# An adaptive-layer-norm style mixing and an MX-quantized feed-forward: x's first loads on two queues, an eviction moved, six unused products

## The chip, the cores and the metric

The kernel runs on one core of a Trainium2 chip. The metric is the time of one execution in device microseconds; the engines are TensorE (PE), VectorE (DVE), ScalarE (ACT), GpSimd (POOL) and SyncE (SP), and sixteen DMA engines move data for all of them.

## The reference, cut to what matters

x is 128 batches of 32 channels by 512, cond a 128 x 128 matrix. A small perceptron on cond gives attention weights over 8 experts; they mix the experts' 32 x 32 matrices into one matrix per batch. The batch's channels are mixed with it, and the result goes through a gated feed-forward whose three linear layers quantize both operands in groups of 32 values:

```
def mx_qdq(x):                       # groups of 32 along the last axis
    shared_exp = floor(log2(max(amax, tiny))) - bias
    xs = x / exp2(shared_exp)        # then rounded to 4 exponent and 3 mantissa bits
    ...
def mx_linear(x, w):
    return einsum('bsh,oh->bso', mx_qdq(x), mx_qdq(w))

h   = gelu(gelu(cond @ W0 + b0) @ W1 + b1)
att = softmax(h @ W2 + b2)                           # 128 x 8
agg_w = einsum('bk,koi->boi', att, weight);  agg_b = att @ bias_k
c   = einsum('boi,bih->boh', agg_w, x) + agg_b[:, :, None]
out = x + mx_linear(silu(mx_linear(c, w_gate)) * mx_linear(c, w_up), w_down)
```

w_gate and w_up are 1376 x 512, w_down is 512 x 1376.

## The kernel before, in words

**Tiles and units.** The 4096 rows (batch and channel) are 32 tiles of 128. Work is cut into units, each of which is quantized by the same pipeline (`UNITS`): w 0 to 5 are rows of gate and up weights, "x" is the first four mixed tiles together, d 0 to 3 are the down weights, and t 0 to 31 are the tiles (the hidden values, and with them the mixed rows of the tile four ahead). p counts the units; x is p = 6.

**The pipeline of a unit.** VectorE takes the maximum of each group (`maxima`, L710). ScalarE makes exponents and inverse scales from it (`scales(p)`, L503 and L508). GpSimd multiplies the values up (L322). ScalarE casts them to eight bits (`cast(p)`, L521, with a small scale tile at L525). VectorE scales them down to bf16 (`scale_down`, L748 or L752). The result is transposed, by a DMA that SyncE issues (`turn`, L381 for weights, L384 for down weights, L392 for tiles) or, for w 5 and x, on TensorE (`turn_rows`, L886), copied out by ScalarE and VectorE (`rows_out`, L567, L759). Each stage waits on a semaphore of the one before; buffers go round over three units.

**Mixing.** x comes in rounds of 16 batches, four tiles each. Round m lies in `X[:, m % 2]`, in four quarters of 32 partitions, each loaded by one DMA of 256 KB (`load_x`, L359). `mix(m)` (L862) makes 16 small products on 32 x 32 parts of the array for one round and waits for all four quarters and, in round 0, for the aggregated expert matrices. ScalarE evicts the four mixed tiles (`evict_mixed`, L562). `mix(1)` also waits for the four evictions of round 0. Rounds 2 and 3 are mixed in pairs of tiles between the feed-forward's first tiles (`mix_pair`, L875).

**The order.** There is no planner: every engine has a list written out by hand. SyncE loads weights 0 and 1, the experts, weights 2 to 5, x's rounds 0 and 1, down weights 0 and 1 (each once an earlier cast is done), then transposes w 0, w 1, loads down 2, transposes w 2, loads down 3, transposes w 3 and w 4, loads x's rounds 2 and 3, and goes on with the transposes of the down weights and tiles. ScalarE issues seven small loads at the start (L492 to L498), then runs gelu, the exponential for the attention, and `scales`, `cast`, evictions in turn. GpSimd's unit 1 waits for the attention's masks as well. On TensorE come the perceptron, the aggregation (L841 to L849), `mix(0)`, `mix(1)`, the turns of w 5 and x, then for each tile j three slices of gate and up products (`gate_up`, L911) and, some tiles behind, the down products (`down`, L929). The first tile's second slice waits for the transposes of w 3 and w 4; tile 4's first for the transpose of tile 0.

PSUM's eight banks are named G, U (three each), Y and CP. The expert matrices are made in U[0] and G[1] and copied out by `aggregated()` ahead of the first mixing. Mixed tiles of rounds 0 and 1 use G[1], U[1], G[2], U[2]; w 5 is turned into U[0] and U[1], x into G[2] and U[2]. So U[0] is free from the aggregation to w 5's turn, and G[1] from the last eviction of round 1 to the first tile's second slice.

Of the kernel before, what the change touches and what calls it, by code (L numbers as in the profile page):

```python
# [6 lines left out]
B, C, D = 128, 32, 512  # L7
BT = P // C
# [17 lines left out]
XRING = 2  # L26
# [33 lines left out]
def span(p):  # L60

    kind, n = UNITS[p]
    if kind == "w":
        return 0, (2 if n == 0 else 4) * XG
    if kind == "x":
        return 0, WG
    return 0 if with_c(p) else XG, XG + F // GROUP
# [12 lines left out]
def pool_count(p):  # L80
    return sum(len(pool_parts(i)) for i in range(p + 1))
# [10 lines left out]
def max_count(p):  # L92
    return sum(2 if with_c(i) else 1 for i in range(p + 1))
# [26 lines left out]
def mixings(m):  # L120

    return m + 1 if m < 2 else m - 1


def adaln_mx_ffn(nc, x, cond, W0, b0, W1, b1, W2, b2, cw, cb, wg, wu, wd, out):
# [5 lines left out]
    x_mix = x.rearrange("(m r c) i d -> m r i c d", r=BT, c=BT)  # L131
# [3 lines left out]
    with ExitStack() as ctx:  # L135
        def sb(name, shape, dt):
            return ctx.enter_context(nc.sbuf_tensor(name, shape, dt))

        def pb(name, shape, dt):
            return ctx.enter_context(nc.psum_tensor(name, shape, dt))  # L140

        def sem(name):
            return ctx.enter_context(nc.semaphore(name))


        X = sb("X", [P, XRING, BT, D], f32)
# [22 lines left out]
        identf = sb("identf", [P, P], f32)  # L169
# [29 lines left out]
        cwbd = sb("cwbd", [P, C // OQ, P], f32)  # L199
# [4 lines left out]
        G = [pb(f"G{n}", [P, 512], f32) for n in range(3)]  # L204
        U = [pb(f"U{n}", [P, 512], f32) for n in range(3)]
# [18 lines left out]
        x_in = [sem(f"x_in{n}") for n in range(BUNCHES)]  # L224
# [26 lines left out]
        def mixed(i):  # L251

            n = i % CRING
            if n < CRING // 2:
                return CX[:, n, :]
            n -= CRING // 2
            return stage[:, n // BUNCH, n % BUNCH * D:(n % BUNCH + 1) * D]
# [8 lines left out]
        def scaled(p, g0, g1):  # L266
            kind, n = UNITS[p]
            a, b = g0 * GROUP, g1 * GROUP
            if kind == "t":
                return S[:, n % 3, a:b]  # L270
            if kind == "x":
                return CX[:, 0:BUNCH, :].rearrange("p t d -> p (t d)")[:, a:b]
            if kind == "d":
                return stage[:, n, a:b]
            if n < STAGES:
                return stage[:, n, a:b]
            return flat[:, (n - STAGES) * WIDE + a:(n - STAGES) * WIDE + b]
# [7 lines left out]
        def upper(ap):  # L285
            return ap.bitcast(i16).rearrange("p (n two) -> p n two", two=2)[:, :, 1]
# [12 lines left out]
        def rescaled(p):  # L299
            if p < APART:  # L300
                return QT[:, :, :, :].rearrange("p n c q -> p (n c q)")[:, WIDE * p:WIDE * (p + 1)]
            return q16[:, p % 3, :]
# [7 lines left out]
        def head_scales(p, g0, g1):  # L310

            return (CP if p % 2 else G[0] if p < AT["d", 0] else Y)[:, g0:g1]
# [14 lines left out]
        def _(sp):  # L327
# [25 lines left out]
            def load_x(m):  # L353
                if 2 <= m - XRING < EARLY:
                    sp.wait_ge(pair_r, 2 * (m - XRING - 1))
                elif m >= XRING:
                    sp.wait_ge(mix_r, mixings(m - XRING))
                for r in range(BT):
                    sp.dma_start(X[C * r:C * (r + 1), m % XRING, :, :], x_mix[m, r, :, :, :]).then_inc(x_in[m], 16)  # L359

            def copy_x(m):
# [40 lines left out]
            load_rows(4)  # L402
            load_rows(5)
            load_x(0)
            load_x(1)
            load_down(0)
            load_down(1)
# [5 lines left out]
            turn(AT["w", 3])  # L413
            turn(AT["w", 4])
            load_x(2)
            load_x(3)
            turn(AT["d", 0])
# [73 lines left out]
        def _(act):  # L491
# [5 lines left out]
            act.dma_start(w2s[:, :], W2).then_inc(mlp_in[2], 16)  # L497
            act.dma_start(b2r[:, :], b2.unsqueeze(0)).then_inc(mlp_in[2], 16)  # L498

            def scales(p):  # L500
                g0, g1 = span(p)
                act.wait_ge(max_r, max_count(p))
                act.activation(ex[:, p % 3, g0:g1], upper(am[:, p % 2, g0:g1]), ACT.Relu, bias=ex_bias[:, 0:1],  # L503
                               scale=1.0 / 128).then_inc(ex_r, 1)
                act.wait_ge(ex_r, p + 1)
                if p >= 3:
                    act.wait_ge(up_pool, pool_count(p - 3))
                act.activation(inv[:, p % 3, g0:g1].bitcast(i32), ex[:, p % 3, g0:g1], ACT.Identity,  # L508
                               bias=inv_bias[:, 0:1], scale=-float(1 << 23)).then_inc(inv_r, 1)
                if p >= HEAD:  # L510
                    act.wait_ge(down_r, p - 2)
                    act.activation(sc[:, p % 3, g0:g1, :].bitcast(i16),
                                   ex[:, p % 3, g0:g1].unsqueeze(2).broadcast_to([P, g1 - g0, 2]),
                                   ACT.Identity, bias=sc_bias[:, 0:1], scale=128.0).then_inc(sc_r, 1)

            def cast(p):
                g0, g1 = span(p)
                act.wait_ge(up_pool, pool_count(p))
                if p >= 3:
                    act.wait_ge(down_r, p - 2)  # L520
                act.activation(q8[:, p % 3, g0 * GROUP:g1 * GROUP], scaled(p, g0, g1), ACT.Copy,  # L521
                               saturate=True).then_inc(cast_r, 1)
                if p >= 2:
                    act.wait_ge(down_r, p - 1)
                act.activation(head_scales(p, g0, g1).bitcast(i32), ex[:, p % 3, g0:g1], ACT.Identity,  # L525
                               bias=wide_bias[:, 0:1], scale=float(1 << 23)).then_inc(wide_r, 1)
# [7 lines left out]
            def gelu(n):  # L534
                act.wait_ge(mlp_pe, n + 2)
                act.activation((h0T, h1T)[n][:, :], MLP[n + 1][:, 0:P], ACT.Gelu).then_inc(mlp_act, 1)

            def exponentials():
                act.wait_ge(nmax_r, 1)
                act.activation(eatt[:, :], MLP[3][:, 0:K], ACT.Exp, bias=nmax[:, 0:1],  # L540
                               accum_out=esum[:, 0:1]).then_inc(exp_r, 1)
# [11 lines left out]
            def evict_mixed(i):  # L553
                m = i // BUNCH
                if 2 <= m < EARLY:
                    act.wait_ge(pair_r, i // 2 - 3)
                else:
                    act.wait_ge(mix_r, mixings(m))
                if i >= CRING + BUNCH:
                    act.wait_ge(up_pool, pool_count(AT["t", i - CRING - AHEAD]) - 1)  # L560
                bank = PAIR[i % 2] if 2 <= m < EARLY else MIXED[i % BUNCH]
                act.activation(mixed(i), bank[:, :], ACT.Identity, bias=abias[:, i:i + 1]).then_inc(c_r, 1)  # L562
# [22 lines left out]
            gelu(0)  # L585
            act.wait_ge(const_r, 4)
            scales(0)
            gelu(1)
            exponentials()
            scales(1)  # L590
            cast(0)
# [4 lines left out]
            aggregated()  # L596
            scales(4)
            cast(3)
            scales(5)
            for i in range(BUNCH):  # L600
                evict_mixed(i)
            cast(4)
            scales(6)
            cast(5)
# [215 lines left out]
        def _(pe):  # L820
# [32 lines left out]
            def mix(m):  # L853
                pe.wait_ge(x_in[m], 64)
                if m == 0:
                    pe.wait_ge(agg_r, 2)
                if m == 1:
                    pe.wait_ge(c_r, BUNCH)
                for c in range(BT):
                    for r in range(BT):  # L860
                        rows = slice(C * r, C * r + C)
                        last = pe.matmul(MIXED[r][C * c:C * c + C, :], aggT[rows, BT * m + c, :], X[rows, m % XRING, c, :],  # L862
                                         start=True, stop=True, tile_position=(C * r, C * c))
                last.then_inc(mix_r, 1)

            def mix_pair(n):
# [9 lines left out]
                                         start=True, stop=True, tile_position=(C * r, C * c))  # L876
                last.then_inc(pair_r, 1)

            def turn_rows(p):
                pe.wait_ge(ident16_r, 1)  # L880
                pe.wait_ge(c_r, 2 * BUNCH)
                pe.wait_ge(down_r, p + 1)
                for i in range(2):
                    for k in range(2 * DC):
                        o = 2 * D * i + k * P
                        last = pe.transpose(TURNED[ON_PE.index(p)][i][:, k * P:(k + 1) * P], rescaled(p)[:, o:o + P], ident16[:, :])  # L886
                    last.then_inc(rows_r, 1)
# [46 lines left out]
            aggregate()  # L934
            mix(0)
            mix(1)
            turn_rows(AT["w", 5])
            turn_rows(AT["x", 0])
            for j in range(TILES):
                for s in range(3):  # L940
# [38 lines left out]
```

## Time and profile before

| | us |
|---|---|
| median of 3 runs | 300.44 |
| lowest and highest | 296.51, 300.79 |
| the profiled execution | 297.9 |
| its span, first to last instruction | 295.8 |
| TensorE busy in it | 253.2 |
| VectorE busy in it | 247.6 |
| ScalarE busy in it | 198.7 |
| GpSimd busy in it | 162.4 |

All times of rows are microseconds from the span's start. A line of the timeline gives start, duration, engine, line, operation, output<-input with their sizes, how many instructions are merged, and in brackets how long the engine idled ahead of it and what released it. A queue entry (SPq, ACTq) is the issuing of a DMA, whose duration is that of the issue alone; the transfer's landing is told apart. Pieces of one merged queue line can include waits between them.

### The profile page before, as it was taken

How to read it: one execution, taken by the hardware profiler on the slowest of the kernel's cores; microseconds unless marked ns; L12 is line 12 of the kernel's file. 1: busy time of each engine (PE TensorE's matmuls, PEld its weight loads, DVE VectorE, ACT ScalarE, POOL GpSimd, SP SyncE). 2: the span in 40 equal slices, each digit the busy share in tenths (PEclk: the TensorE clock that was granted, in tenths of full speed). 3: DMA queues.
4: the chain of work that ended last, by engine and by line, in shares of the span. 5: the costliest groups of instructions: out<-in, count | busy, mean ns of one | idle time of the engine just before them, and what ended most of it. 6: DMA issues, size and time to landing. Idle time of an engine off the chain costs nothing.

```text
span 295.8 us, 4217 instructions
## 1 busy us (share of the span) xinstructions
PE 253.2 (86%) x1419; PEld 122.1 (41%) x1444; DVE 247.6 (84%) x280; ACT 198.7 (67%) x338; POOL 162.4 (55%) x104
## 2 busy tenths in 40 slices
PE   3452326599899999999999999999999999989995
PEld 2350023244344444443444344434443444444442
DVE  5799799779988888887888788878887888889892
ACT  3667899378766666668666866686668666666600
POOL 1798685344556666656466646664666466653300
PEclk9996555999999999999999999999999999999999
DMA  7999999997449799979798969796998688763367
GB/s 236 345 279 220 223 262 204 233 203 213 81 84 245 112 221 132 253 134 198 128 232 117 237 81 254 137 241 124 257 173 157 106 149 141 136 137 69 84 119 240
DMA packets 90574, 53.23 MB, mean 180 GB/s; under 512 B 77464, under 2 KB 77978, under 8 KB 90458
## 3 DMA queue, kind: packets, MB, share of 16 engines
q1 hardware_dynamic: 86516, 46.48, 70.3%
q0 software_dynamic: 3456, 6.29, 15.5%
q10 hardware_dynamic: 582, 0.20, 0.3%
q8 instruction: 11, 0.18, 0.3%
q14 instruction: 9, 0.07, 0.1%
HBM read 25.57 MB, written 14.68 MB: 136 GB/s over the span
## 4 chain that ended last, share of the span: by engine, by line
PE 57%; DMA 12%; DVE 10%; ACT 9%; issue 6%; SPq 4%; DVEq 0%; ACTq 0%
PE G L911 20%; PE U L911 19%; PE Y L929 9%; PE CP L929 6%; DMA QT<-q 6%; DVE am L710 5%; DMA X<-in_x_dram 5%; ACT CX L562 3%; DVE S L763 2%; PE U L929 2%; DVE q L752 2%; ACT S L581 2%; ACT stage L562 1%; SPq L335 1%; ACT q L521 1%
## 5 line engine op out<-in xcount | busy, mean ns | idle before, releaser
L911 PE MATMUL G<-wT,QT 128*128 128x512 bf16 (+1 forms) x329 | 116.0, 356 | 3.5 <-DMA QT<-q 2.4
L911 PE MATMUL U<-wT,QT 128*128 128x512 bf16 (+1 forms) x330 | 116.1, 356 | 0.7 <-issue 0.5
L322 POOL TENSOR_TENSOR S<-S,inv 128x1376 f32<-128x1376 f32 (+1 forms) x33 | 84.8, 2568 | 11.5 <-DVE q L725 10.0
L763 DVE TENSOR_TENSOR S<-S,U 128x512 f32<-128x512 f32 (+1 forms) x96 | 60.5, 632 | 33.7 <-ACT S L581 33.7
L581 ACT ACTIVATE S<-G 128x512 f32<-128x512 f32 (+1 forms) x96 | 52.8, 551 | 52.6 <-PE U L911 49.2
L710 DVE TENSOR_REDUCE am<-S 128x43 f32<-128x1376 f32 (+1 forms) x34 | 55.3, 1626 | 1.1
L532 ACT ACTIVATE q<-q 128x1888 bf16<-128x1888 fp8e4 (+1 forms) x33 | 56.1, 1703 | 0.0
L911 PEld LDWEIGHTS G<-wT,QT 128*128 128x128 bf16 x336 | 32.8, 98 | 43.6 <-DVE S L763 6.1
L911 PEld LDWEIGHTS U<-wT,QT 128*128 128x128 bf16 x336 | 32.8, 98 | 32.3
L322 POOL TENSOR_TENSOR S<-stage,inv 128x512 f32<-128x512 f32 x16 | 16.6, 1038 | 47.1 <-DVE q L725 47.1
L752 DVE TENSOR_TENSOR q<-q,sc 128x1888 bf16<-128x1888 bf16 (+2 forms) x34 | 37.5, 1106 | 0.1
L725 DVE TENSOR_SCALAR q<-S 128x1888 fp8e4<-128x1888 f32 (+1 forms) x32 | 35.3, 1103 | 0.1
L929 PE MATMUL CP<-wdT,QT 128*128 128x512 bf16 (+1 forms) x151 | 35.1, 379 | 0.2
L929 PE MATMUL Y<-wdT,QT 128*128 128x512 bf16 (+1 forms) x149 | 35.0, 379 | 0.3
L322 POOL TENSOR_TENSOR S<-CX,inv 128x512 f32<-128x512 f32 x12 | 12.5, 1041 | 39.3 <-DVE q L725 27.2
L322 POOL TENSOR_TENSOR stage<-stage,inv 128x1376 f32<-128x1376 f32 (+2 forms) x8 | 22.8, 2856 | 12.6 <-ACT inv L508 8.5
L710 DVE TENSOR_REDUCE am<-stage 128x16 f32<-128x512 f32 (+3 forms) x24 | 25.2, 1051 | 2.4 <-DMA stage<-in_L_ffn_w_up_dram 2.4
L503 ACT ACTIVATE ex<-am,ex_bias 128x59 int16<-128x59 int16 (+3 forms) x43 | 14.8, 343 | 18.6 <-DVE am L710 18.5
L929 PEld LDWEIGHTS CP<-wdT,QT 128*128 128x128 bf16 (+1 forms) x154 | 15.1, 98 | 16.4
L929 PEld LDWEIGHTS Y<-wdT,QT 128*128 128x128 bf16 (+1 forms) x154 | 15.1, 98 | 16.3
L468 POOL DMA_DIRECT2D out_dram<-yo x24 | 20.8, 868 | 0.0
L911 PE MATMUL U<-wT,XT 128*128 128x512 bf16 (+1 forms) x48 | 17.9, 378 | 1.6 <-DVE XT L759 1.4
(120 smaller groups left out, 241.0 us busy)
## 6 DMA issues: line engine op xcount, KB each, us to landing
X<-in_x_dram SPq DMA_DIRECT2D x32, 256.0 KB, 5.3
out_dram<-yo POOLq DMA_DIRECT2D x24, 256.0 KB, 4.3
stage<-in_L_ffn_w_down_dram SPq DMA_DIRECT2D x4, 688.0 KB, 11.6
yo<-in_x_dram SPq DMA_DIRECT2D x8, 256.0 KB, 3.6
out_dram<-yo SPq DMA_DIRECT2D x8, 256.0 KB, 2.5
stage<-in_L_ffn_w_gate_dram SPq DMA_DIRECT2D x3, 512.0 KB, 5.2
stage<-in_L_ffn_w_up_dram SPq DMA_DIRECT2D x3, 512.0 KB, 6.4
S<-in_L_ffn_w_gate_dram SPq DMA_DIRECT2D x1, 512.0 KB, 8.6
```

The costliest lines, as they stand in the source:

```text
L322: return eng.tensor_tensor(groups(scaled(p, g0, g1)), groups(values(p, g0, g1)), inv[:, p % 3, g0:g1].unsqueeze(2).broadcast_to([P, g1 - g ...
L468: pool.dma_start(out_rows[:, t:t + 1, :], yo[:, t % YRING:t % YRING + 1, :], accum_op=ALU.add).then_inc(added[t % YRING], 16)
L503: act.activation(ex[:, p % 3, g0:g1], upper(am[:, p % 2, g0:g1]), ACT.Relu, bias=ex_bias[:, 0:1], scale=1.0 / 128).then_inc(ex_r, 1)
L532: act.activation(q16[:, p % 3, a:b], q8[:, p % 3, a:b], ACT.Copy).then_inc(conv_r, 1)
L562: act.activation(mixed(i), bank[:, :], ACT.Identity, bias=abias[:, i:i + 1]).then_inc(c_r, 1)
L581: act.activation(hidden(t, s), G[s][:, 0:SLICES[s]], ACT.Silu).then_inc(silu_r, 1)
L710: dve.tensor_reduce(am[:, p % 2, g0:g1], groups(values(p, g0, g1)), AX.X, ALU.max, apply_absolute_value=True).then_inc(max_r, 1)
L725: dve.tensor_scalar(q8[:, p % 3, a:b], scaled(p, *span(p)), QMAX, -QMAX, ALU.min, ALU.max, saturate=False).then_inc(round_r, 1)
L752: dve.tensor_tensor(pairs(q16[:, p % 3, a:b]), pairs(src), sc[:, p % 3, g0:g1, :].unsqueeze(2).broadcast_to([P, g1 - g0, GROUP // 2, 2]), ...
L763: dve.tensor_tensor(hidden(t, s), hidden(t, s), U[s][:, 0:SLICES[s]], ALU.mult).then_inc(mul_r, 1)
L911: last = pe.matmul(bank[:, 0:w], xk, wT[:, m * DC + k, OFF[s]:OFF[s] + w], start=(k == 0), stop=(k == DC - 1))
L929: last = pe.matmul(summed(j)[:, :], QT[0:n, j % QRING, DC + c, :], wdT[0:n, c, :], start=(c == 0), stop=(c == FC - 1))
```

## The change

x's first two rounds are loaded half by SyncE (quarters 0 and 1, the lower 64 partitions) and half by ScalarE (quarters 2 and 3, the upper 64), which issues them behind its second gelu and ahead of the exponential. Rounds from 2 on are as before. ScalarE evicts round 0's four mixed tiles ahead of `scales(5)` and not behind it. TensorE makes four products into U[0] ahead of w 5's turn and two into G[1] ahead of x's turn: f32, 128 rows, 512 columns, from the identity and the expert tile, with no semaphore. Nobody reads them.

```diff
-                for r in range(BT):
+                for r in range(BT // 2 if m < XRING else BT):
                     sp.dma_start(X[C * r:C * (r + 1), m % XRING, :, :], x_mix[m, r, :, :, :]).then_inc(x_in[m], 16)
...
+            def load_upper_x(m):
+
+                for r in range(BT // 2, BT):
+                    act.dma_start(X[C * r:C * (r + 1), m, :, :], x_mix[m, r, :, :, :]).then_inc(x_in[m], 16)
...
             scales(0)
             gelu(1)
+            load_upper_x(0)
+            load_upper_x(1)
             exponentials()
             scales(1)
...
             scales(4)
             cast(3)
-            scales(5)
             for i in range(BUNCH):
                 evict_mixed(i)
+            scales(5)
             cast(4)
...
+            def warm_up(bank, n):
+
+                for i in range(n):
+                    pe.matmul(bank[:, :], identf[:, :], cwbd[:, 0:BT, :].rearrange("p o q -> p (o q)"), start=True, stop=True)
...
             mix(0)
             mix(1)
+            warm_up(U[0], 4)
             turn_rows(AT["w", 5])
+            warm_up(G[1], 2)
             turn_rows(AT["x", 0])
```

## Rows read from the trace of the kernel before

**Rows 1.** The page: busy shares of the engines, and TensorE's clock in 40 slices.
```profile
PE 253.2 (86%) x1419; PEld 122.1 (41%) x1444; DVE 247.6 (84%) x280; ACT 198.7 (67%) x338; POOL 162.4 (55%) x104
...
PEclk9996555999999999999999999999999999999999
```

**Rows 2.** Windows: stretch, length, each engine's busy time, granted clock, DMA share, GB/s.
```profile
20.00:30.00 10.00, 2.74 (x36) 0.82 (x35) 10.00 (x5) 7.88 (x13) 8.52 (x4) 0.72 1.08 205
...
8.00:20.00 12.00, 6.26 (x27) 5.59 (x27) 10.85 (x16) 8.04 (x14) 10.14 (x5) 1.00 1.05 350
...
78.00:290.00 212.00, 208.15 (x1120) 98.91 (x1140) 179.98 (x205) 141.65 (x242) 115.23 (x78) 1.00 0.82 158
```

**Rows 3.** The chain that ended last, 0 to 110 us: start, duration, what.
```profile
13.71 14.33 DMA X<-in_x_dram
...
50.02 3.23 DMA wT<-QT
...
56.46 1.82 issue
...
73.65 4.12 DMA QT<-q
```

**Rows 4.** Timeline of SyncE's queue, 11 to 56 us.
```profile
11.49 5.32 SPq L359 DMA_DIRECT2D X<-in_x_dram  x8
...
16.18 0.63 SPq L359 DMA_DIRECT2D X<-in_x_dram  x1
...
19.42 14.25 SPq L381 DMA_TRANSPOSE wT<-QT  x1
...
51.37 3.91 SPq L359 DMA_DIRECT2D X<-in_x_dram  x8
```

**Rows 5.** Issues in narrow windows (6.7, 10.9, 16.2 us): KB, us to landing.
```profile
stage<-in_L_ffn_w_up_dram SPq DMA_DIRECT2D x1, 512.0 KB, 6.2
...
S<-in_L_ffn_w_up_dram SPq DMA_DIRECT2D x1, 192.0 KB, 12.6
...
X<-in_x_dram SPq DMA_DIRECT2D x1, 256.0 KB, 17.7
```

**Rows 6.** Timeline of TensorE: the turns, and the first paired mixing.
```profile
41.05 1.86 PE L886 MATMUL U<-ident,q 128*128 128x128 bf16 x16 [5.09 <-DVE q L748]
45.18 1.01 PE L886 MATMUL G<-ident,q 128*128 128x128 bf16 x8 [2.26 <-DVE q L748]
...
58.28 0.58 PE L875 MATMUL Y<-X,aggT 32*32 32x512 f32 x1 [1.82 <-issue]
...
58.71 0.59 PE L875 MATMUL Y<-X,aggT 32*32 32x512 f32 x1
```

**Rows 7.** Timeline of ScalarE, its own DMA issues among it.
```profile
1.66 0.54 ACTq L494 DMA_DIRECT2D b0r<-in_L_cond_b_dram  x1
...
10.96 0.27 ACT L540 ACTIVATE eatt<-U,nmax 128x8 f32<-128x8 f32 x1 [0.60 <-DVE nmax L671]
...
28.56 0.35 ACT L503 ACTIVATE ex<-am,ex_bias 128x64 int16<-128x64 int16 x1 [1.10 <-DVE am L710]
...
30.28 0.69 ACT L562 ACTIVATE CX<-G,abias 128x512 f32<-128x512 f32 x1 [0.99 <-PE U L862]
...
35.69 1.89 ACT L521 ACTIVATE q<-S 128x2048 fp8e4<-128x2048 f32 x1
```

**Rows 8.** Timelines of VectorE and, in the last row, GpSimd.
```profile
13.19 2.28 DVE L710 TENSOR_REDUCE am<-stage 128x64 f32<-128x2048 f32 x1
...
32.73 2.29 DVE L710 TENSOR_REDUCE am<-CX 128x64 f32<-128x2048 f32 x1 [2.01 <-ACT CX L562]
...
55.93 0.69 DVE L763 TENSOR_TENSOR S<-S,U 128x512 f32<-128x512 f32 x1 [1.70 <-ACT S L581]
...
62.13 0.69 DVE L763 TENSOR_TENSOR S<-S,U 128x512 f32<-128x512 f32 x1 [1.43 <-ACT S L581]
...
29.37 3.64 POOL L322 TENSOR_TENSOR S<-S,inv 128x2048 f32<-128x2048 f32 x1 [0.20 <-ACT inv L508]
```

## The prediction

> **What bounds the kernel now.** I read the page's busy shares first. TensorE is busy for 86% of the span, VectorE for 84%; the slice row of the clock shows TensorE at about half its speed for four slices near the start and at full speed behind them [rows 1]. Next the windows: from 78 to 290 us TensorE is busy 208.15 of 212 us [rows 2]. That stretch is bound by TensorE, none of its code changes, and whatever this change does has to show as an earlier or later start of it. So the question is what sets the first 78 us.
>
> There the chain of waits names four things [rows 3]: x's first load (to 28.04 us), the last transpose into wT (to 53.25), a stall of 1.82 us ahead of the first paired mixing at 58.28, and the transpose of tile 0, which lets tile 4 begin at 77.9. The reader is to see that three of them are transfers. SyncE's queue explains them [rows 4]: it issues the 8 quarter loads of x from 11.49 to 16.81, reaches the first transpose at 19.42 and is held on it for 14.25 us, until 33.67, about when x's eighth quarter lands (16.18 + 17.7 = 33.9 [rows 5]). Everything behind it follows without a pause: the transposes to 51.33, then x's third round (the eight issues from 51.37 carry rounds 2 and 3; the paired mixing at 58.28 is the first to need round 2, which is the 1.82 us stall). And the transfers are slow just there: 350 GB/s from 8 to 20 us, while weights fill 128 partitions, 205 GB/s from 20 to 30 us, while quarters of x fill 32 each [rows 2].
>
> A second path runs beside it over the engines. VectorE is busy all of 20 to 30 us [rows 2] and waits 2.01 us for the first mixed tiles at 32.73, then 1.70 us at 55.93 and 1.43 us at 62.13 for silu results [rows 8]. These last two idle times are what VectorE can give back if the transfers come sooner, 3.1 us.
>
> **Part 1, x's upper half on ScalarE's queue.** SyncE loses 4 of 8 issues, 4 x 0.67 = 2.7 us of issuing [rows 4], which is hidden: it stands for 14.25 us behind them anyway. What counts is when the transfers drain. Before, 2.10 MB of x at 205 GB/s are 10.2 us. After, 1.05 MB stay behind the weights, 5.1 us at that rate; the other 1.05 MB go beside the weights and lengthen that phase by 3.0 us at 350 GB/s, or 5.1 us if they move no faster than x does now. Sum 8.1 to 10.2 us, so SyncE comes free 0 to 2.1 us sooner. I take 1.5, nearer to the fast end, because weights then keep the partitions busy that x leaves out. Each round of x gains likewise, round 1 more than round 0.
> The row shows 205 against 350 GB/s for narrow destinations [rows 2]. The Trainium skill ("SBUF — State Buffer", section on the DMA port swizzle) says that DMA bandwidth depends on how many of the 16 ports the partitions reach; by it 64 upper partitions use other ports than the lower ones, and an estimate by it is the fast end or more. The other rule that bears on it is a rival, below.
>
> ScalarE pays. Its own issues took 0.54 us in the dearest row and SyncE's x issues 0.67 on average [rows 4, 7]; I take 0.45 x 4 = 1.8 us, of which 0.6 us lie in the idle time ahead of the exponential [rows 7]. The exponential, the attention masks and all of VectorE and GpSimd behind them start 1.2 us later; bounds 0.6 (4 x 0.3 - 0.6) and 2.1 (4 x 0.67 - 0.6). The cover is VectorE's 2.01 us at 32.73.
> The weights pay too. Rows 2 (the third load) land at 6.76 + 6.2 = 13.0 us [rows 5] and VectorE takes them at 13.19 [rows 8]: no slack. If upper x takes up to half of the transfers from 10 us on, they land 0 to 3 us later. Against the 1.2 us that VectorE is late by now, 0 to 1.8 more; I take 0.8. So VectorE is 2.0 us late at 32.7, just its idle time there. The last weights (10.96 + 12.6 = 23.6 us [rows 5]) are wanted at 26 or later and have slack.
>
> **Part 2, first mixing evicted ahead of scales(5).** Before, scales(5) ran at 28.56, GpSimd multiplied its rows from 29.37 to 33.01, and evictions filled 30.28 to 32.7 [rows 7, 8]. After, scales(5) waits for the four evictions, so GpSimd starts about 0.85 us behind them (two activations of 0.35 and their gaps). It ends 0.85 + 3.64 = 4.5 us behind the evictions, against 0.3 before (33.01 to 32.7). Next in line is the cast of these rows, which began 3.0 us behind them (35.69); so this path is longer by 1.5 us, and equal if evictions end 1.5 us sooner, at 31.2. What it takes away is 0.75 us of scales ahead of an eviction that waits for x anyway. With x 1.5 us sooner I count part 2 as nil; at x's old time it is +1.5 us on the engines' path.
>
> **Part 3, six unused products.** Each is an f32 product of 512 columns in two records; one such record follows another by 0.43 us at full clock (58.28 to 58.71 [rows 6]), so 0.86 us a product, 1.7 at half. Four of them are 3.4 to 6.9 us in TensorE's gap of 5.09 us ahead of the first turns (41.05), two are 1.7 to 3.4 us in the gap of 2.26 us ahead of the second (45.18) [rows 6]. Cost 0 if the clock rises on the way, at most 1.8 + 1.2 us. With x sooner the gap grows, and I take 0. The gain is small: 1.86 us of turns halved, but VectorE copies them out only when its own queue comes to it, and eight products of the first tile are hidden behind the wT transposes.
>
> **Sum.** Transfers' path: -1.5 us at 53.25, 58.28 and so at 77.9. Engines' path: +2.0 - 2.01 + 0 = 0 at 52.96, with 3.1 us of idle time behind it, so it does not cap a gain of 1.5. The profiled execution took 297.9 us, so 296.4; the median of the three runs is 2.5 us above it (300.44), which gives 298.9. I forecast **298.9 us**.
>
> **Rivals.**
> *More gain.* Upper x overlaps nearly free, SyncE comes free 3.6 us sooner (10.2 us less 5.1 and half of 3.0), and of that VectorE can give back its 3.1 us and, with tiles 2 and 3 following closer, the rest: 3.6 us off, 296.8. For it: two halves of the partitions at once. Against: the weights' phase already runs at 350 GB/s, so there is little to overlap into.
> *No change.* The same bytes must pass before the first transpose; x costs its 10.2 us wherever it stands, SyncE is held until 33.7 as before, round 2 of x is there at 58.2 and the time is 300.4. For it: the slow end of my bound. Against: the rate depends on the destination, 205 against 350 [rows 2]. Beside it stands the Trainium skill ("DMA: Bandwidth & Descriptors", section "Issuing engines are not separate DMA queues"): DMAs of any issuing engine run on the same 16 DMA engines and interleave, which would give this case.
> *Slower.* VectorE's path takes over. Its place is VectorE's maxima of x at 32.73; it decides when they start after 35.8 us (32.73 and the 3.1 us of idle time behind), that is when all delays on VectorE's queue pass 2.01 + 3.1 = 5.1 us. With my dearest ordinary values they don't: third weights load 3 us late (2.8 against 13.19), GpSimd's late start 1.5, together 4.3. They do if ScalarE's issues slow down as SyncE's do behind a full queue: at twice SyncE's 0.67 us they cost 5.4 us; less the idle 0.6, plus 1.8 for the weights and 1.5 for GpSimd, VectorE is 8.1 us late, 3.0 past the point: 303.4. If ScalarE were held once as long as SyncE is (14.25 us, less 0.6 and 5.1), it would be 309. Against it: ScalarE has a queue of its own, empty by then, and its first seven issues ran beside SyncE's at 0.54 us or less [rows 7].
> *Slower by the clock.* The products raise the clock early, it falls again in the wait for wT, and tile 0 and 1 run at half: some 3 us, 303.4. For it: the clock fell once, between 20 and 30 us, when TensorE had nothing to do [rows 2]. Against: the first tile keeps TensorE busier than anything there.
>
> **Numbers.** Forecast case 0.45; more gain 0.17; no change 0.18; slower by weights and issues 0.14 (0.04 of it the long hold); clock 0.06. Range: 294.6, which takes in more gain and the low end of the runs' spread (296.51 to 300.79 of one kernel), to 303.9, which takes in both slower cases but the long hold. A difference under 2% (6 us) is about what a measurement of this kernel can't tell from none. VectorE's whole giveback is about 5 us, so faster by over 2% has 0.05, slower by over 2% 0.07, within 0.88.
>
> **What would show it.** Right: x's round 0 lands before 27 us and round 1 before 32; the first transpose releases SyncE near 32; the last wT lands near 51.7, the first paired mixing starts near 56.8, tile 4 near 76.4. ScalarE's four issues take about 0.45 us each and the exponential starts near 12.2. VectorE's maxima of x start near 32.7. The clock is at full before the first tile. Wrong: the third weights load landing at 15 us or later with VectorE idle in front of it, issues on ScalarE of over 1 us, SyncE held until 33.7 or later, or a half-speed clock behind 53 us. All of it fails if the stretch from tile 4 to the end is not 218 us again.

## The result and the profile after

The change makes the kernel slower: median 299.68 us of 22 runs against 297.49 of 22 of the kernel before, ratio 1.0075 (95% interval 1.0054 to 1.0095). The forecast was 1.5 us faster. That the 298.9 us of the forecast lie only 0.8 us from the 299.68 measured is luck: they start from 300.44, the median of three runs, and over 22 runs the kernel before has 297.49.

The kernel before spreads from 294.57 to 300.79 us, and single profiled executions differ by as much as the effect, so one profile serves for the mechanism only. Times below are ratios to the kernel before, run beside each variant (6 to 12 executions of the variant, 23 to 35 of the kernel before), with a 95% interval; none of the differences reaches 2%. Each ratio leaves out the executions more than 1.5% above their kernel's fastest, and where few of the kernel before are left by that (5 of 23 for mid_evict and late_evict_again, 12 of 23 for odd_late, late_products, later_evict and warm_held) the medians of all executions stand beside it. The first profile after the change comes from an execution of 297.65 us, the fastest of the 22.

The page of the changed kernel, busy shares and clock, against [rows 1]:

```profile
PE 260.2 (88%) x1456; PEld 123.4 (42%) x1456; DVE 246.5 (83%) x280; ACT 198.4 (67%) x338; POOL 162.4 (55%) x104
...
PEclk9995579899999999999999999999999999999999
```

TensorE is busy 7 us more. The granted clock now rises earlier, and falls once more (the 8) before it stays up. Windows, against [rows 2]:

```profile
78.00:290.00 212.00, 209.08 (x1140) 98.67 (x1139) 179.29 (x205) 140.84 (x241) 114.93 (x77) 1.00 0.83 159
...
8.00:20.00 12.00, 6.28 (x26) 5.61 (x26) 7.94 (x15) 7.81 (x13) 10.08 (x5) 1.00 1.05 314
20.00:30.00 10.00, 0.58 (x8) 0.39 (x6) 10.00 (x5) 7.30 (x11) 7.11 (x3) 0.68 1.08 257
```

The steady stretch is bound by TensorE as before. The transfers lose from 8 to 20 us (314 GB/s against 350) nearly what they gain from 20 to 30 (257 against 205): together 6.3 MB against 6.2. SyncE's queue, against [rows 4]:

```profile
11.34 6.92 SPq L359 DMA_DIRECT2D X<-in_x_dram  x4
...
20.09 10.46 SPq L381 DMA_TRANSPOSE wT<-QT  x1
...
49.85 3.91 SPq L359 DMA_DIRECT2D X<-in_x_dram  x8
```

It is released from its first transpose at 30.55 (33.67 before), 3.1 us sooner and outside the forecast's bounds of 0 to 2.1; it is then held again, and comes to round 2 of x at 49.85 (51.37), the 1.5 us that were forecast. Landings of the issues at 7.76, 10.87 and 13.36 us, last number us from issue to landing, against [rows 5]:

```profile
stage<-in_L_ffn_w_up_dram SPq DMA_DIRECT2D x1, 512.0 KB, 11.6
...
S<-in_L_ffn_w_up_dram SPq DMA_DIRECT2D x1, 192.0 KB, 16.8
...
X<-in_x_dram SPq DMA_DIRECT2D x1, 256.0 KB, 16.6
```

The fourth weights load lands at 19.4, the last one at 27.7 (23.6 before), and round 0's last quarter, now behind them all, at 30.0 instead of 28.0. Round 1's last quarter (issued at 17.36, 15.0 us to landing) lands at 32.4 instead of 33.9. Timeline of ScalarE, against [rows 7]:

```profile
8.90 1.80 ACTq L503 DMA_DIRECT2D X<-in_x_dram  x4
...
12.03 0.27 ACT L545 ACTIVATE eatt<-U,nmax 128x8 f32<-128x8 f32 x1
...
32.18 0.69 ACT L567 ACTIVATE CX<-G,abias 128x512 f32<-128x512 f32 x1 [3.04 <-PE U L869]
...
34.48 0.36 ACT L508 ACTIVATE ex<-am,ex_bias 128x64 int16<-128x64 int16 x1
...
38.98 1.91 ACT L526 ACTIVATE q<-S 128x2048 fp8e4<-128x2048 f32 x1 [1.10 <-POOL S L322]
```

Timelines of VectorE and (last row) GpSimd, against [rows 8]:

```profile
12.42 0.29 DVE L683 TENSOR_TENSOR attm<-eatt,pick_r 128x128 f32<-128x128 f32 x1 [1.64 <-ACT eatt L545]
...
13.22 2.28 DVE L717 TENSOR_REDUCE am<-stage 128x64 f32<-128x2048 f32 x1
...
19.43 2.29 DVE L717 TENSOR_REDUCE am<-stage 128x64 f32<-128x2048 f32 x1 [1.84 <-DMA stage<-in_L_ffn_w_up_dram]
...
34.64 2.29 DVE L717 TENSOR_REDUCE am<-CX 128x64 f32<-128x2048 f32 x1 [1.95 <-ACT CX L567]
...
46.05 2.29 DVE L755 TENSOR_TENSOR q<-q,G 128x2048 bf16<-128x2048 fp8e4 x1 [1.15 <-ACT G L530]
...
61.85 0.69 DVE L770 TENSOR_TENSOR S<-S,U 128x512 f32<-128x512 f32 x1
...
35.30 3.64 POOL L322 TENSOR_TENSOR S<-S,inv 128x2048 f32<-128x2048 f32 x1 [4.44 <-ACT inv L513]
```

Read from the top: VectorE idles 1.84 us for the fourth weights load, is 1.9 us late at x's maxima, and the rows of w 5 reach GpSimd 5.9 us late and the cast 3.3 us late. At 61.85 the idle times of [rows 8] are used up. In this execution that just sufficed: the first tile's third slice ended at 57.5, the paired mixing came at 57.48 (58.28 before), tile 4 at 77.06 (77.90). Tile 4's first product, before and after:

```profile
77.90 0.38 PE L911 MATMUL G<-wT,QT 128*128 128x512 bf16 x1 [1.22 <-DMA QT<-q]
...
77.06 0.38 PE L923 MATMUL G<-wT,QT 128*128 128x512 bf16 x1 [1.19 <-DMA QT<-q]
```

### The profile page after: what moved, and what is told of

It reads as the page before. It is cut to its first block, busy times and chain, and to the rows that moved or that the text cites. A ratio compares the mean times of both kernels' runs of the same rounds, so it can differ in the third digit from the quotient of the medians.

```text
span 295.5 us, 4266 instructions
## 1 busy us (share of the span) xinstructions
PE 260.2 (88%) x1456; PEld 123.4 (42%) x1456; DVE 246.5 (83%) x280; ACT 198.4 (67%) x338; POOL 162.4 (55%) x104
## 4 chain that ended last, share of the span: by engine, by line
PE 59%; DMA 12%; ACT 10%; DVE 8%; issue 4%; SPq 4%; POOL 2%; DVEq 0%; ACTq 0%
PE G L923 20%; PE U L923 20%; PE Y L941 9%; PE CP L941 6%; DMA QT<-q 6%; DMA X<-in_x_dram 6%; DVE am L717 4%; ACT CX L567 3%; DVE S L770 2%; PE U L941 2%; DVE q L759 2%; ACT S L586 2%; ACT stage L567 1%; SPq L335 1%; POOL S L322 1%
## 5 line engine op out<-in xcount | busy, mean ns | idle before, releaser
L923 PE MATMUL G<-wT,QT 128*128 128x512 bf16 x336 | 118.7, 357 | 3.8 <-DMA QT<-q 2.9
L923 PE MATMUL U<-wT,QT 128*128 128x512 bf16 x336 | 118.3, 357 | 0.0
L941 PE MATMUL Y<-wdT,QT 128*128 128x512 bf16 (+1 forms) x154 | 35.6, 379 | 0.0
L923 PE MATMUL G<-wT,XT 128*128 128x512 bf16 (+1 forms) x48 | 17.9, 377 | 1.7 <-DVE XT L766 1.7
```

The source lines that it names most:

```text
L923: last = pe.matmul(bank[:, 0:w], xk, wT[:, m * DC + k, OFF[s]:OFF[s] + w], start=(k == 0), stop=(k == DC - 1))
L941: last = pe.matmul(summed(j)[:, :], QT[0:n, j % QRING, DC + c, :], wdT[0:n, c, :], start=(c == 0), stop=(c == FC - 1))
```

## The experiments

Every ratio is to the kernel before; the letters of the theories are those of the expectations. First the parts alone and the change again.

**loads_only**: only the two `load_upper_x` calls and the shortened SyncE loop. Expected: 

> Only x's upper halves on ScalarE's queue; scales(5) stays ahead of the evictions and no unused products are made. Theory A (the loads carry the loss: the upper halves go ahead of weights that VectorE still wants): the fourth weights load lands near 19.4 us and VectorE idles 1.8 us for it, as in the changed kernel; 1 to 2 us slower than before. Theory B (the loads gain and the eviction order loses): SyncE is released 1.5 us sooner and the time is 1 to 2 us under before. Theory C (the sum is of small parts): within 0.5 us of before.


Measured 1.0022 (0.9994 to 1.0049). Its profile has x's first mixing at 30.05 (28.08 before), SyncE at round 2 at 50.71. That is theory C: gain and loss nearly cancel.

**evict_only**: `scales(5)` behind the four evictions. Expected: 

> Only the first four evictions ahead of scales(5). Theory B (the eviction order carries the loss): GpSimd starts its rows of w 5 near 33.5 us instead of 29.4, the cast of them near 37 instead of 35.7, TensorE's turn of x some 1.5 us later, and the time is 1 to 2 us over before. Theory A: these 1.5 us are taken up by VectorE's idle time behind them and the time is that of before within 0.5 us.


Measured 1.0019 (0.9984 to 1.0054), an interval that takes in one. The mechanism shows in the profiles all the same: VectorE idles 1.14 or 1.15 us ahead of scaling x down in every kernel with the moved eviction, and 0.34 to 0.36 us in those without.

**warm_only**: the six products. Expected: 

> Only the six unused products. If they carry the loss (theory D): the first four end near 41.6 and the other two delay the turn of x by about 1 us, 1 us slower. Theories A and B: within 0.5 us of before, since both gaps hold them once the clock has risen.


Measured 1.0060 (1.0034 to 1.0085): the largest of the three, with theory D (a second run of this kernel, six_again below, gave 1.0031). Timeline of TensorE and, last row, VectorE:

```profile
36.21 4.88 PE L887 MATMUL U<-cwbd,identf 128*128 128x512 f32 x8
41.03 1.05 PE L896 MATMUL U<-ident,q 128*128 128x128 bf16 x16
...
47.96 0.38 PE L921 MATMUL G<-wT,XT 128*128 128x512 bf16 x1 [1.75 <-DVE XT L764]
...
53.45 0.59 PE L921 MATMUL G<-wT,XT 128*128 128x512 bf16 x1 [3.60 <-DMA wT<-QT]
53.83 0.63 PE L921 MATMUL U<-wT,XT 128*128 128x512 bf16 x1
...
57.69 0.69 DVE L768 TENSOR_TENSOR S<-S,U 128x512 f32<-128x512 f32 x1 [3.52 <-ACT S L586]
```

The four products end at 41.1, so the turn of w 5 is not late. The clock is up at 47.96 (0.38 us a product), so the first slice is done early, TensorE waits 3.60 us for wT, and now the clock falls: the second and third slice run at half speed (0.63, and 0.50 for the narrower third), the first tile ends at 59.3 and not 56.5, and VectorE idles 3.52 us and not 1.70. In the kernel before, the first slice at half speed filled part of that wait (1.78 us were left), and the second ran at full speed.

**after_again**: the changed kernel, unaltered. Expected: 

> The changed kernel once more, beside the others. All theories: 2.2 us over before (ratio 1.0075). Its first profiled execution was the fastest of its 22, so a second one should show what an ordinary one has more: theory A expects the fourth weights load later than 19.4 us or x's first round later than 30.0 us; if it differs from tile 4 on instead (a stretch of more than 218 us), the loss lies behind the head of the kernel.


Measured 1.0082 (1.0046 to 1.0118). A second, ordinary execution (301.4 us; span 299.0). Timelines of TensorE and, first row, VectorE:

```profile
20.42 2.29 DVE L717 TENSOR_REDUCE am<-stage 128x64 f32<-128x2048 f32 x1 [2.50 <-DMA stage<-in_L_ffn_w_up_dram]
...
32.53 1.05 PE L869 MATMUL G<-X,aggT 32*32 32x512 f32 x1 [11.34 <-DMA X<-in_x_dram]
...
58.47 0.63 PE L923 MATMUL U<-wT,XT 128*128 128x512 bf16 x1
```

The fourth weights load comes at 20.4, x at 32.5, and the first tile runs at half speed until 58.9, since the clock had risen and fallen again in the gaps ahead. Tile 4 starts at 80.73, 2.8 us after that of the kernel before; the loss lies in the head, as theory A expects.

**loads_evict**: the change without products. Expected: 

> The changed kernel without its six unused products. Theory D (the products lift the clock too early; it falls again in the wait for the wT transposes, and the first tile's products run at half speed): removing them takes back most of the 0.8%, the time is within 0.3% of before. Theory E (the loss is the late start of the engines' path by the two other parts together, 0.2 + 0.2% alone and more together): 0.6 to 0.8% over before, as the changed kernel.


Measured 1.0030 (1.0002 to 1.0058): of some 0.8%, about 0.5 goes with the products, though this interval and that of after_again overlap a little.

Then the place of ScalarE's issues, and the halves.

```diff
             scales(2)
+            load_upper_x(0)
+            load_upper_x(1)
             cast(1)
```

**loads_late** (this, with the two calls ahead of `exponentials()` taken out, no moved eviction, no products). Expected: 

> Only the upper halves on ScalarE's queue, issued 7 us later (between scales(2) and cast(1), near 16.3 us), so that they do not go ahead of the weights that VectorE wants first, and run beside the lower halves. Theory A (queue position decides): the fourth weights load lands before VectorE wants it (17.5 us), x's first round lands at 24 to 26 us against 28.0 before and 30.0 in the change, SyncE is released 3 to 4 us sooner, and the time is 0.5 to 1% under before. Rival (the 16 DMA engines are shared, x costs its 10 us wherever it is queued): x's first round lands at 28 us or later, SyncE is released within 1.5 us of before, the time is that of before.


Measured 0.9928 (0.9896 to 0.9959): 0.7% faster than before. x's first mixing at 27.69 was sooner than before by only 0.4 us and not by 2 to 4, but no weights are late and SyncE comes to round 2 at 48.91.

**late_evict** (the same with the moved eviction). Expected: 

> As loads_late, and the first evictions ahead of scales(5). Theory A: with x's first round sooner the evictions no longer keep GpSimd waiting, so this is as fast as loads_late or 0.3% faster. Rival: GpSimd starts its rows of w 5 2 us or more later than before (29.4) and the gain of loads_late shrinks by 0.3%.


Measured 0.9900 (0.9868 to 0.9933), the lowest ratio of all. **late_evict_again**, expected: 

> late_evict a second time, as the version that beats both kernels: 1.0% under before, interval clear of zero.


Measured 0.9957 (0.9863 to 1.0052), medians of all executions 295.69 against 298.60, which is 1.0% less: same direction, though the ratio's interval isn't clear of one. Whether the moved eviction adds to loads_late is not shown.

**odd_late**: late_evict with the quarters split 0 and 2, 1 and 3.

```diff
-                for r in range(BT // 2 if m < XRING else BT):
+                for r in (range(0, BT, 2) if m < XRING else range(BT)):
...
-                for r in range(BT // 2, BT):
+                for r in range(1, BT, 2):
```

Expected: 

> As late_evict, but the quarters are split the other way: SyncE loads quarters 0 and 2, ScalarE quarters 1 and 3, so that the two queues' heads are both in the lower 64 partitions first, then both in the upper 64. Theory F (the gain of late_evict is from filling both halves of the partitions at once): from 20 to 28 us the transfers move 200 to 220 GB/s as before the change and not 270, the first transpose releases SyncE near 33.5 us, and the time is near before, at most 0.4% under. Theory G (the gain is from two queues or the shorter SyncE queue, whatever the destination): 1.0% under before, as late_evict.


Measured 1.0002 (0.9965 to 1.0038), medians of all executions 296.61 against 298.07: by the ratio the gain is gone, as theory F has it, by the medians half of it is left (0.5% under). Windows of 20 to 28 us, in this order before, late_evict, odd_late, each a kernel of its own:

```profile
20.00:28.00 8.00, 0.82 (x4) 0.53 (x3) 8.00 (x4) 7.19 (x11) 6.72 (x3) 0.78 1.07 198
```
```profile
20.00:28.00 8.00, 1.32 (x21) 0.95 (x36) 7.97 (x4) 7.34 (x11) 6.71 (x3) 1.00 1.07 270
```
```profile
20.00:28.00 8.00, 1.15 (x20) 0.68 (x34) 8.00 (x4) 7.07 (x10) 6.71 (x3) 1.00 1.06 256
```

The time leans to theory F; the rate in this window (256) does not, it is nearer to 270 than to 198. The difference comes later: x's first mixing starts at 27.54 as in late_evict (27.64), but SyncE is through its third transpose at 36.13 (35.19 in late_evict) and at round 2 at 50.53 (47.62), and tile 4 starts at 77.15 (75.61). From x's first mixing to tile 4 that is 49.6 us in odd_late, 48.0 in late_evict and 49.8 in the kernel before. So what the other split loses is the whole shortening of this stretch, seen in one profile each.

The clock column (0.78, 1.00, 1.00) explains nothing of this. TensorE has next to nothing to do in the window, and a 1.00 of that column is not to be trusted by itself: the pages of loads_only, loads_late, late_evict, late_evict_again and odd_late show full clock throughout, and yet their first tile starts with products of some 0.6 us, as in the kernel before. A row of late_evict:

```profile
50.23 0.63 PE L923 MATMUL U<-wT,XT 128*128 128x512 bf16 x1
```

What this document says of the clock inside a tile is therefore read from the time of a product, 0.38 us at full speed and 0.63 at half.

**mid_evict**: the calls one line sooner, ahead of `scales(2)`. Expected: 

> As late_evict, with ScalarE's four issues one step sooner (between cast(0) and scales(2), near 14.5 us and not 16.3). Theory A (the issues must come when the weights that VectorE wants next have landed): the fourth weights load (15.7 us before) lands by 17.5, x no sooner than in late_evict; 0.7 to 1.0% under before. If half-way costs half, the fourth load is late by 1 us and the gain 0.5%.


Measured 1.0089 (1.0037 to 1.0142), but the medians of all executions are 298.50 against 298.60. Timelines of ScalarE and of VectorE:

```profile
11.51 0.38 ACTq L503 DMA_DIRECT2D X<-in_x_dram  x1
11.86 1.28 ACT L526 ACT_TABLE_LOAD   x1
...
13.15 1.06 ACT L526 ACTIVATE q<-stage 128x1024 fp8e4<-128x1024 f32 x1
...
22.87 2.29 DVE L717 TENSOR_REDUCE am<-S 128x64 f32<-128x2048 f32 x1 [0.91 <-DMA S<-in_L_ffn_w_up_dram]
```

One line sooner in the program is 4.5 us sooner on the queue: the issue went at 11.51, ahead of the cast that stands before it in the code. The fifth and sixth weights loads were late (0.91 and 0.89 us idle) and x's mixing came at 30.80. Tile 4 started at 77.88, as in the kernel before (77.90). So the gain of late_evict is gone, and whether there is a loss is not shown: the ratio has one, the medians and the profile have none.

**later_evict**: the calls behind `scales(3)`. Expected: 

> As late_evict with ScalarE's issues 4 us later still (behind scales(3), near 20.5 us). Theory A (both halves should be queued when the weights end): upper quarters land later than lower ones, x's first round at 28 to 29 us; 0.5 to 1% under before, not better than late_evict.


Measured 1.0176 (1.0119 to 1.0233), medians of all executions 302.25 against 298.07. Issued at 20.91, x came far later than any theory said. Timeline of VectorE:

```profile
41.59 2.29 DVE L717 TENSOR_REDUCE am<-CX 128x64 f32<-128x2048 f32 x1 [9.75 <-ACT CX L567]
```

x's first mixing is at 36.93. That the upper halves then stand beside a queue of SyncE full of down weights is a likely cause, not a shown one.

**late_products**: late_evict with the six products, so the whole change but for the place of the issues. Expected: 

> The whole change with nothing altered but the place of ScalarE's four issues (between scales(2) and cast(1)). If the place of the issues is the only fault: 1% under before. Theory D (the products cost 0.5% by letting the clock fall in the first tile): 0.3 to 0.6% under before, with the first or second slice's products at 0.63 us in the profile.


Measured 0.9928 (0.9882 to 0.9973), medians of all executions 295.33 against 298.07: the place alone turns 0.8% of loss into 0.7% of gain. Here only the first slice ran at half speed (0.58 to 0.63), which is hidden.

Last the products.

**warm_filled**: warm_only with `warm_up(G[1], 4)` between the first tile's first two slices. Expected: 

> The kernel before with the six unused products, and four more into G[1] between the first tile's first and second slice, where TensorE otherwise waits 3.6 us for the wT transposes. Theory D: the clock stays at full speed, the second slice's products take 0.38 us and not 0.59 us, VectorE's idle time of 3.52 us ahead of its second gating shrinks to that of before (1.7) or less, and the 0.6% of the six products alone is gone; within 0.2% of before. Rival (the products cost by their mere time or by something else in TensorE's queue): four more make it worse, 0.8% over.


Measured 1.0083 (1.0045 to 1.0121), as the rival said. **warm_held**: products in all gaps (4, 3, 2 and 3). Expected: 

> The kernel before with ten or more unused products spread over all of TensorE's gaps up to the first tile's second slice (4, 3, 2, 3), so that it is never idle for 2 us. Theory D: the clock stays at full, the second slice starts when wT is there (53.4) with products of 0.38 us; within 0.3% of before, better than the 0.6% of the six alone. Rival H (any product there costs, because in many executions they run at half speed themselves and push the turns and the first tile back): 0.8% or more over before.


Measured 1.0104 (1.0028 to 1.0179), medians of all executions 300.96 against 298.07. The two profiled executions were the longest of their kernels (304.44 and 303.44 us, x's first mixing only at 31.6 and 31.4), so no times are compared with theirs. But in warm_held's the full-width products of tiles 0 and 1 all took about 0.38 us: the clock can stay up, and that execution was long all the same. **held_again**, the same kernel, expected: 

> The kernel with twelve products in all the gaps once more; its first profiled execution was a disturbed one in which all transfers were some 10% slower. Theory D: the clock stays at full into the steady stretch and VectorE's idle time ahead of its second gating is 1.7 us or less; the time is within 0.3% of before. If it is again 0.8% or more over with the clock at full throughout, the fall of the clock is not what the products cost.


Measured 1.0085 (1.0040 to 1.0131). Its windows, and its TensorE in tile 1:

```profile
56.00:58.00 2.00, 1.18 (x17) 0.33 (x18) 1.98 (x2) 0.67 (x1) 0.00 (x0) 1.00 1.08 231
58.00:60.00 2.00, 1.78 (x6) 0.75 (x6) 1.18 (x2) 1.97 (x5) 0.04 (x1) 0.65 1.07 230
60.00:62.00 2.00, 2.00 (x6) 0.76 (x5) 0.58 (x1) 0.76 (x2) 2.00 (x2) 0.50 1.26 224
...
59.26 0.63 PE L921 MATMUL U<-wT,XT 128*128 128x512 bf16 x1 [0.22 <-issue]
```

The clock held to about 58.7 and then fell, behind the next gap (1.89 us for x's round 2, ahead of 56.82). From the paired mixing to tile 4 this took 21.5 us and not 19.6 as before. In this execution the fill moved the fall from tile 0 to tile 1 and did not avoid it.

**four_only**, expected: 

> The kernel before with only the first four unused products (into U[0], ahead of w 5's turn). Theory D (early lift of the clock, then a fall inside the first tile): the clock is up near 41 us, falls in the idle time of the two turns, and the first tile runs as before or at half speed a little longer; 0 to 0.4% over before. Rival H (the products' own time at half speed pushes the turns): the same, 0.3 to 0.6%, with w 5's turn later than 41.1 in the profile.


Measured 1.0031 (0.9996 to 1.0067); its clock fell twice, the second time in tile 1 (21.3 us to tile 4). **two_only**, expected: 

> The kernel before with only the last two products (into G[1], ahead of x's turn). Theory D: alone they rarely lift the clock before the first tile; near before (within 0.2%). Rival H: at half speed they take 3.4 us in a gap of 2.3 and x's turn is 1.2 us late, VectorE's copies with it; 0.4% over before.


Measured 1.0006 (0.9968 to 1.0044); the two products took 2.79 us and lifted the clock, which fell at the end of tile 0's second slice. **six_again**, expected: 

> The kernel before with the change's six products, a second time. Theory D: 0.3 to 0.8% over before, and the second slice of the first tile again at 0.63 us a product with the clock's fall in the wait for wT. Rival: the first 0.6% was drift between the runs, and this one is within 0.2% of before.


Measured 1.0031 (0.9994 to 1.0067), half of warm_only's; here the fall met the first slice, which is hidden, and the first tile ended at 56.6, as before.

## Why the prediction was wrong

**The failed step is in part 1**, "Each round of x gains likewise, round 1 more than round 0". The sum of the transfers was right in size: SyncE's third transpose ends at 36.67 and not 38.23, 1.6 us sooner against 1.5 forecast. But that is the time at which the whole queue has drained, and only round 1, the last of it, gained the like (32.4 instead of 33.9). Round 0 of x waits for its lower quarters too, and these stayed behind all weights while 1 MB more went in front of the weights: 30.0 us instead of 28.0. In four profiles with the issues at 8.9 to 9.1 us (the change twice, loads_only, loads_evict) the first mixing starts at 29.98, 32.53, 30.05 and 31.38. In the kernel before it starts at 28.08, and in the six other profiles of kernels that load x as before between 26.22 and 28.95 (the two long executions of warm_filled and warm_held, 31.6 and 31.4, left out). The total was booked as a gain of each member.

The gain is there too. From x's first mixing to tile 4 the kernel before takes 49.8 us, and these four take 47.1 to 48.2. So tile 4 comes sooner only where x is late by less than that: 1.9 us late and 2.7 won in the first profile, 4.5 late and 1.6 won in after_again.

**The weights' price was put at the wrong load.** The prediction charged 0.8 us to the third (13.0), which lands at 12.7. The fourth, which it did not look at, slips from 15.7 (7.77 + 7.9 before) to 19.4, VectorE idling 1.84 us, and the last from 23.6 to 27.7. That the last weights have slack was right (VectorE took them at 28.21 without idling), but the fourth had only 1.8 us of it (15.7 to 17.48). The place of the issues tests both points, and with one edit each: 1.0022 in loads_only becomes 0.9928 in loads_late, and 1.0082 of the whole change becomes 0.9928 in late_products, with the same bytes issued at 15.9 us and no weights load that VectorE waits for from the fourth on.

**ScalarE's price was right and VectorE hardly paid it.** Four issues took 1.80 us as forecast, the exponential started 1.07 us late (1.2). VectorE's mask, 1.13 us before, took 0.29 us, and its next maxima started at 13.22 as before (13.19).

**Part 2** was set to nil on the ground that x comes 1.5 us sooner. With x 1.9 us later the bound applied and more: evictions 1.9 us late, GpSimd 0.7 us behind them, the cast at 38.98 is 3.3 us late, 1.9 from x and 1.4 from the order (1.5 forecast at x's old time). Alone its cost is within the noise (1.0019).

**Part 3** was set to 0 in the sum, the second failed term; its mechanism stood among the rivals, with 0.06 and a price of 3 us. Products alone gave 1.0060 and 1.0031; with and without them the change gave 1.0082 and 1.0030. In eight of eight profiles of kernels with products (those of warm_filled and warm_held left out) the clock had risen ahead of tile 0 and half-speed products came again in tile 0 or 1. In the ten without, the kernel before among them, TensorE came to tile 0 at half speed and ran most or all of its first slice so, which is hidden. What costs is half speed beyond that slice: four products or more of it in five of the eight (after_again, warm_only, four_only, two_only, held_again), and in one of the ten (evict_only). The fall costs 0 to 3 us by the slice it meets: nothing in tile 0's first, 2.8 us in its second and third (warm_only), 1.9 in tile 1 (held_again). So a single profile can show no loss at all, as the first one did. The rival spoke of one fall in a wait; that the place of the fall differs from execution to execution was missing. Twelve products cost no less (1.0085) than six, although in held_again's profile, counted from x's mixing, the turns came at most 0.2 us later than before; what of this is the fall in tile 1 and what the products themselves stays open.

**The slower rival through VectorE** had its point of decision, 35.8 us for x's maxima, from which on each us counts. The first profile has them at 34.6 and mid_evict at 35.5, and neither is late at tile 4; loads_evict has them at 36.0 and is 0.7 us late, later_evict at 41.6 and is 6.4 us late, 5.8 of it by this reckoning. after_again has them at 37.2 and is 2.8 us late, of which this gives 1.4. That part of the reasoning stands; its 0.14 was too little.

**Two rules that the prediction weighed.** Queues of several engines share the same DMA engines (the Trainium skill, "DMA: Bandwidth & Descriptors", section "Issuing engines are not separate DMA queues"). The trace agrees: with ScalarE's 1 MB in flight the fourth weights load, on SyncE's queue, landed at 19.4 us and not 15.7, and all transfers from 8 to 30 us together stayed at 6.3 MB against 6.2. The bandwidth of a transfer depends on how many ports its partitions reach (the Trainium skill, "SBUF — State Buffer", section on the DMA port swizzle). The times of late_evict and odd_late, 0.9900 and 1.0002 with the same queues and bytes, go with that; their rates from 20 to 28 us, 270 and 256 GB/s, hardly do. So that the partitions are the reason is likely and not shown.

## What to carry over

When part of a load goes to a second queue, follow each waiting reader's own last byte: what goes in front of whom, and which reader has no slack. Here 7 us of difference in the time of issue, with all else the same, decided between 0.8% slower and 0.7% faster (after_again, late_products). Products that only keep TensorE busy paid in no run here: where waits of 2 to 4 us followed them ahead of the steady stretch, they traded half speed in hidden work for half speed in work that is not hidden. And where one kernel's executions spread over 2%, a ratio that drops the long ones has to be read beside the medians of all: mid_evict is 0.9% slower by one and equal by the other.

## What was not expected of the hardware

A DMA issue on ScalarE's queue overtook the activation written before it: 11.51 us against 13.15 for the cast ahead of it in the code (mid_evict). VectorE's 128 x 128 mask took 1.13 us at 11.35 while GpSimd multiplied a tile (10.44 to 12.33), and 0.29 us at 12.42 in the changed kernel, where that tile had ended at 12.11. In the 12 of 20 profiles in which the mask started before the end of GpSimd's tile, it ended 0.14 to 0.16 us behind it, whenever it had started (before 12.48 and 12.33, warm_held 14.33 and 14.17). So of ScalarE's 1.07 us only 0.23 were left at the mask's end (12.48 and 12.71). And x issued at 20.91 us was mixed only at 36.93, 4.4 us after the latest of the kernels that issued it at 8.9.
